# Four transformer layers on one core: masked attention reordered, query slots moved in four strided transfers, expert weights folded in float32

## The chip, the core and the metric

The kernel runs on one core of a Trainium2 chip. The core has five engines with their own instruction streams: TensorE (PE in the profile, with its weight loads as PEld), VectorE (DVE), ScalarE (ACT), GpSimd (POOL) and SyncE (SP), which only issues DMAs here. They work in order, each in its own stream, and meet through semaphores that the kernel writes by hand. The metric is the device time of one launch in microseconds.

## The reference, cut to what matters

A batch of 32 sequences, 128 tokens of 128 features each, goes through four gated residual layers. The change touches the third layer and the preparation of the weights of the first, third and fourth.

```python
x = x + tanh(g_xattn[0]) * xattn0(layernorm(x), ctx)   # 16 heads of 64, no mask
x = x + tanh(g_ffn[0])   * ffn0(layernorm(x))          # token shift, relu squared
x = x + tanh(g_xattn[1]) * xattn1(layernorm(x), ctx)   # 16 heads of 8, mask, biases
x = x + tanh(g_ffn[1])   * experts(layernorm(x))       # 8 experts, best 2, low-rank additions

# xattn1
scores = einsum('bhqd,bhkd->bhqk', q, k) / sqrt(8)
attn = softmax(where(mask == 0, -inf, scores))
x = einsum('bhqk,bhkd->bhqd', attn, v)                 # then @ Wo + bo

# experts: for each of W1, W3 (up) and W2 (down)
base = einsum('td,ehd->teh', xf, W)
low  = einsum('ter,ehr->teh', einsum('td,erd->ter', xf, A), B)   # rank 16
h = base + low + b
```

## The kernel before, in words

The program has five blocks, one after the other, with a meeting of all engines between them: the preparation, the attention without a mask, the token-shift layer, the masked attention, and the experts. Each block gives every engine one stream, written out by hand or as a loop over steps.

All products run in float16 pairs: a float32 value is kept as a high half and a low half (value minus high), and a product is three matmuls, high by high, high by low, low by high (`product`, lines 113 to 117, so the profile shows these three lines for nearly every matmul). ScalarE writes the high half from PSUM (`hi_...`, `take_hi`), VectorE the low half (`lo_...`, `take_lo`), and GpSimd the low half of the probabilities, which lie in SBUF (`pr_lo`, line 1350).

**Preparation.** SyncE and ScalarE issue all weight loads. The low-rank additions of the experts are folded into the weights once: up = W1 + B1 A1, for 3 matrices, in 12 "folds" of one PSUM bank each. Before the change a fold takes pairs: W is split into a high half (ScalarE, line 346 and 350) and a low half (GpSimd, line 405), A by ScalarE and VectorE (lines 348 and 432), B is turned by TensorE and then split; then five matmuls for each of 48 tiles (lines 517, 518, 115 to 117). The folded bank is split again (`take_hi` on ScalarE, line 333, `take_lo` on VectorE, line 420). VectorE has one stream for all that: splits, statistics of x (line 437), scaled weights (lines 463 and 466), the low halves of the folds, the bias of the masked attention.

**Masked attention.** The batch goes in 8 sets of 4 sequences; one sequence is a step. Each of 16 heads has 8 features only, so heads are packed in 4 groups of 4: group g lies in partitions 32g to 32g+31, and in slot i of `q_slots` only the head 4g+i of each group is kept, all else is zero. So one matmul of a slot gives the scores of four heads. SyncE fills the slots from `q_all` once for a set (`slots`, line 1327, one transfer a head) and the keys from `k_all` (`groups`, line 1336). Step b on TensorE (`run`, from line 1645): `scores` of b (lines 1599, 1608, 1614); `times_v` of the last group of b-1; `rough` scores of a = b+1 for slots 0 and 1 (lines 1586 and 1588, two PSUM banks in turn); `turn_o` of b-1 (line 1636); then `rough` 2 and 3, `times_v` of groups 0 to 2 of b, `output` of b-1 (lines 115 to 117 and 1642), `mask_scores` of a (line 1599), `turn_peaks` of a (line 1594), and one projection of a later set in each step. ScalarE takes two exponentials of each group from PSUM (lines 1392 and 1393). VectorE takes the largest rough score of each row, one reduction a slot (`maxima`, line 1469), and the normalisation, the low half, the residual and the statistics of b-1 (`norm` lines 1479 and 1482, `lo_o` 1487, `residual` 1492 and 1494), and the turned peaks (`clip_peaks`, line 1474). A product with v needs the exponentials (`c_exp`) and their low halves (`c_lo`); `turn_peaks` needs all four maxima (`c_max`); a projection needs the residual of b-1 (`c_res`), since it writes the same bank. GpSimd splits the probabilities of the four groups in order, and once for a set it computes the means and scales of the next layer norm, before the set's last step.

Of the kernel before, what the change touches and what calls it, by code (L numbers as in the profile page):

```python
# [31 lines left out]
P = 128  # L32
# [13 lines left out]
def gated_layers(nc, x, ctx, mask, g_xattn, g_ffn, wq0, wk0, wv0, wo0, w_r, w_k, w_v, mu_r, mu_k,  # L46
# [3 lines left out]
    with ExitStack() as whole:  # L50
# [24 lines left out]
        slot_of = sb("slot_of", [P, HG])  # L75
# [93 lines left out]
        with ExitStack() as prep:  # L169
# [11 lines left out]
            rows_s = stage_sb("rows_s", [NCOL, P])  # L181
            one_minus_mu = stage_sb("one_minus_mu", [P, 2])
# [8 lines left out]
            a1_s = stage_sb("a1_s", [R, E, P])  # L191
            a3_s = stage_sb("a3_s", [R, E, P])
            a2_s = stage_sb("a2_s", [R, E, C * P])
            bb1_s = stage_sb("bb1_s", [P, E * C, R])
            bb3_s = stage_sb("bb3_s", [P, E * C, R])
            bb2_s = stage_sb("bb2_s", [P, E, R])


            bb1_T = stage_sb("bb1_T", [P, 2, E * C, P], F16)
            bb3_T = stage_sb("bb3_T", [P, 2, E * C, P], F16)  # L200
            bb2_T = stage_sb("bb2_T", [P, 2, E, P], F16)
            a1_p = stage_sb("a1_p", [P, 2, E, P], F16)
            a3_p = stage_sb("a3_p", [P, 2, E, P], F16)
            a2_p = stage_sb("a2_p", [P, 2, E, C * P], F16)
            w1_p = stage_sb("w1_p", [P, 2, E * C, P], F16)
            w3_p = stage_sb("w3_p", [P, 2, E * C, P], F16)
            w2_p = stage_sb("w2_p", [P, 2, E, C * P], F16)
            ident16 = stage_sb("ident16", [P, P], F16)
# [6 lines left out]
            up_loaded = sem("up_loaded")  # L215
            SMALL, MATS, LORA, UP = 12 * 16, 7 * 16, 6 * 16, 3 * 16
# [8 lines left out]
            w_hi = sem("w_hi")  # L225
            a_hi = sem("a_hi")
            a_lo = sem("a_lo")
            w_lo = sem("w_lo")
# [11 lines left out]

            def turns():
# [4 lines left out]
                for src, dst, n in ((bb1_s, bb1_T, E * C), (bb3_s, bb3_T, E * C), (bb2_s, bb2_T, E)):  # L246
                    for q in range(n // 4):
                        yield ([src[:, c, :] for c in range(4 * q, 4 * q + 4)],
                               [flat(dst[0:R, w, 4 * q:4 * q + 4, :]) for w in range(2)])
                yield ([mix_s[:, c, :] for c in range(3)] + [wg_s[:, :]], mix_T[:, :])  # L250
                yield [rows_s[:, :]], cols[:, :]

            TURNS = list(turns())
            NT = len(TURNS)

            A_SPLITS = [(p[0:R], a[:, :, :]) for p, a in ((a1_p, a1_s), (a3_p, a3_s), (a2_p, a2_s))]
            W_SPLITS = [(p, w[:, :, :]) for p, w in ((w1_p, w1_s), (w3_p, w3_s), (w2_p, w2_s))]
            FOLDS = G + 3 * (E * C // 4)

            def fold_target(n, part):  # L260
                if n < G:
# [3 lines left out]
                which, q = divmod(n - G, E * C // 4)  # L265
                return (up1, up3, down)[which][:, part, 4 * q:4 * q + 4, :]


            MID = G + 2
            JOBS = ([("turn", n) for n in range(G)] + [("fold", n) for n in range(G)]  # L270
                    + [("turn", n) for n in range(G, NT - 2)] + [("fold", n) for n in range(G, MID)]
                    + [("turn", NT - 2), ("turn", NT - 1)] + [("fold", n) for n in range(MID, FOLDS)])
            PLACE = {job: at for at, job in enumerate(JOBS)}

            def has_lo(job):
                return job[0] == "fold" or isinstance(TURNS[job[1]][1], list)
# [3 lines left out]
            def parts(job):  # L280

                place = bank[PLACE[job] % 8]
                if job[0] == "fold":
                    return [fold_target(job[1], w) for w in range(2)], place[:, :].rearrange("p (c d) -> p c d", d=P)
                dst = TURNS[job[1]][1]
                dst = dst if isinstance(dst, list) else [dst]
                return dst, place[0:dst[0].shape[0], 0:dst[0].shape[1]]

            heads = stage_sb("heads", [P, H])
# [3 lines left out]
            def _(sp):  # L293
                sp.dma_start(wq0_s[:, :], wq0).then_inc(qk_loaded, 16)
                sp.dma_start(wk0_s[:, :], wk0).then_inc(qk_loaded, 16)
                sp.dma_start(bb1_s[:, :, :], bb1.rearrange("e (c p) r -> p (e c) r", p=P)).then_inc(lora_loaded, 16)
                sp.dma_start(bb3_s[:, :, :], bb3.rearrange("e (c p) r -> p (e c) r", p=P)).then_inc(lora_loaded, 16)
                sp.dma_start(bb2_s[:, :, :], bb2.rearrange("e d r -> d e r")).then_inc(lora_loaded, 16)
                sp.dma_start(a1_s[:, :, :], a1.rearrange("e r d -> r e d")).then_inc(lora_loaded, 16)
                sp.dma_start(a3_s[:, :, :], a3.rearrange("e r d -> r e d")).then_inc(lora_loaded, 16)  # L300
                sp.dma_start(a2_s[:, :, :], a2.rearrange("e r h -> r e h")).then_inc(lora_loaded, 16)
                sp.dma_start(w1_s[:, :, :], w1.rearrange("e (c p) d -> p (e c) d", p=P)).then_inc(up_loaded, 16)
                sp.dma_start(w3_s[:, :, :], w3.rearrange("e (c p) d -> p (e c) d", p=P)).then_inc(up_loaded, 16)
                sp.dma_start(w2_s[:, :, :], w2.rearrange("e d h -> d e h")).then_inc(up_loaded, 16)
# [1760 lines left out]
```

## Time and profile before

| what | us |
|---|---|
| median of 3 runs (1116.78 to 1122.09) | 1121.76 |
| the profiled execution | 1118.15 |
| its span | 1116.4 |
| outside the span, by difference | 1.75 |
| preparation, to the first instruction of the next block | 61.87 |
| masked attention, its first normalisation to its last statistics | 554.50 to 820.32 |

TensorE is busy for 967.7 us (87% of the span), VectorE 829.7, ScalarE 669.9, GpSimd 592.9. The profile's page splits the span into 40 slices; TensorE is at 9 tenths in most, and at 0 to 6 tenths in the first four and around the starts of the blocks. The granted TensorE clock is given as a share of full speed.

### The profile page before, as it was taken

How to read it: one execution, taken by the hardware profiler on the slowest of the kernel's cores; microseconds unless marked ns; L12 is line 12 of the kernel's file. 1: busy time of each engine (PE TensorE's matmuls, PEld its weight loads, DVE VectorE, ACT ScalarE, POOL GpSimd, SP SyncE). 2: the span in 40 equal slices, each digit the busy share in tenths (PEclk: the TensorE clock that was granted, in tenths of full speed). 3: DMA queues.
4: the chain of work that ended last, by engine and by line, in shares of the span. 5: the costliest groups of instructions: out<-in, count | busy, mean ns of one | idle time of the engine just before them, and what ended most of it. 6: DMA issues, size and time to landing. Idle time of an engine off the chain costs nothing. (4 is left out here: it accounts for less than half of the span.)

```text
span 1116.4 us, 34980 instructions
## 1 busy us (share of the span) xinstructions
PE 967.7 (87%) x12162; PEld 678.6 (61%) x12207; DVE 829.7 (74%) x2033; ACT 669.9 (60%) x1324; POOL 592.9 (53%) x878
## 2 busy tenths in 40 slices
PE   3559999999999999969349888898849999999997
PEld 3537877777777778747215544454426666666665
DVE  6968888888888888847437666776527777777775
ACT  4527767777677777636217666666526666666664
POOL 3844545555545555543506676677635555554554
PEclk9769999999999999988769999999859999999999
DMA  9230000000000000000000000000000000000000
GB/s 249 59 86 11 12 10 9 12 12 9 9 9 11 12 9 9 6 1 1 0 16 18 15 16 14 14 17 16 2 1 2 11 11 11 0 9 9 9 9 11
DMA packets 36915, 20.92 MB, mean 19 GB/s; under 512 B 20790, under 2 KB 32364, under 8 KB 36844
## 3 DMA queue, kind: packets, MB, share of 16 engines
q1 hardware_dynamic: 35228, 18.72, 7.1%
q10 hardware_dynamic: 1616, 1.25, 0.4%
q8 instruction: 46, 0.75, 0.3%
q14 instruction: 25, 0.20, 0.1%
HBM read 12.61 MB, written 2.10 MB: 13 GB/s over the span
## 5 line engine op out<-in xcount | busy, mean ns | idle before, releaser
L660 POOL TENSOR_TENSOR prob_lo<-prob,prob_hi 128x512 f16<-128x512 f32 x128 | 148.1, 1157 | 183.0 <-ACT prob_hi L699 183.0
L1781 POOL TENSOR_TENSOR g_s<-g,g_s 128x512 f16<-128x512 f32 x128 | 145.6, 1158 | 141.7 <-ACT g_s L1814 141.7
L1350 POOL TENSOR_TENSOR pr_lo<-pr,pr_hi 128x512 f16<-128x512 f32 x128 | 143.9, 1156 | 95.2 <-ACT pr_hi L1393 95.2
L1913 DVE SCALAR_TENSOR_TENSOR g<-bank,cols,silu 128x512 f32<-128x512 f32 x128 | 94.0, 747 | 42.9 <-ACT silu L1807 22.1
L698 ACT ACTIVATE prob<-bank 128x512 f32<-128x512 f32 x128 | 76.3, 596 | 81.1 <-PE bank L934 78.0
L1807 ACT ACTIVATE silu<-bank,cols 128x512 f32<-128x512 f32 x128 | 86.8, 684 | 59.8 <-PE bank L117 58.8
L1392 ACT ACTIVATE pr<-bank 128x512 f32<-128x512 f32 x128 | 80.5, 629 | 49.2 <-PE bank L1614 49.2
L115 PE MATMUL bank<-xcT,qk 128*128 128x128 f16 x512 | 95.6, 224 | 11.4 <-DVE v_s L782 7.6
L1814 ACT ACTIVATE g_s<-g 128x512 f16<-128x512 f32 x128 | 79.8, 628 | 33.1 <-DVE g L1913 21.2
L115 PE MATMUL bank<-zT,up 128*128 128x512 f16 x256 | 98.1, 383 | 0.0
L117 PE MATMUL bank<-zT,up 128*128 128x512 f16 x256 | 98.0, 383 | 0.0
L116 PE MATMUL bank<-zT,up 128*128 128x512 f16 x256 | 98.0, 383 | 0.0
L787 DVE TENSOR_REDUCE peak<-bank 128x4 f32<-128x512 f32 x128 | 87.5, 684 | 11.9 <-PE bank L914 11.9
L116 PE MATMUL bank<-xcT,qk 128*128 128x128 f16 x512 | 95.2, 223 | 0.0
L117 PE MATMUL bank<-xcT,qk 128*128 128x128 f16 x512 | 95.2, 223 | 0.0
L1469 DVE TENSOR_REDUCE peak_rows<-bank 128x4 bf16<-128x512 f32 x128 | 85.2, 686 | 11.0 <-PE bank L1588 10.9
L115 PE MATMUL bank<-down,g_s 128*128 128x128 f16 x512 | 89.2, 219 | 4.5 <-POOL g_s L1781 4.5
L1923 DVE SCALAR_TENSOR_TENSOR acc<-bank,gate,acc 128x128 f32<-128x128 f32 x256 | 72.1, 344 | 27.4 <-PE bank L117 26.7
L775 DVE TENSOR_TENSOR t_s<-bank,t_s 128x512 f16<-128x512 f32 x128 | 89.1, 713 | 3.7 <-ACT t_s L685 3.7
L116 PE MATMUL bank<-down,g_s 128*128 128x128 f16 x512 | 89.1, 219 | 0.0
L117 PE MATMUL bank<-down,g_s 128*128 128x128 f16 x512 | 89.1, 219 | 0.0
L685 ACT ACTIVATE t_s<-bank 128x512 f16<-128x512 f32 x128 | 77.7, 607 | 18.9 <-PE bank L117 18.9
(301 smaller groups left out, 3426.6 us busy)
## 6 DMA issues: line engine op xcount, KB each, us to landing
ctx_in<-ctx SPq DMA_DIRECT2D x32, 64.0 KB, 1.8
ctxT<-xcT SPq DMA_DIRECT2D x32, 64.0 KB, 2.0
q_slots<-q_all SPq DMA_DIRECT2D x128, 16.0 KB
x_out<-acc SPq DMA_DIRECT2D x8, 256.0 KB, 2.3
w_s<-L_ffn_W SPq DMA_DIRECT2D x1, 1024.0 KB, 10.3
k_groups<-k_all SPq DMA_DIRECT2D x32, 32.0 KB, 1.9
wq_s<-L_xattn_w_q SPq DMA_DIRECT2D x1, 512.0 KB, 4.1
wk_s<-L_xattn_w_k SPq DMA_DIRECT2D x1, 512.0 KB, 5.3
```

The lines of the kernel that those rows point to most:

```text
L115: pe.matmul(to, left[0], right[0], start=start, stop=False)
L116: pe.matmul(to, left[0], right[1], start=False, stop=False)
L117: return pe.matmul(to, left[1], right[0], start=False, stop=stop)
L660: pool.tensor_tensor(prob_lo[:, par, :], prob[:, par, :], prob_hi[:, par, :], ALU.subtract).then_inc(problo_done, 1)
L775: dve.tensor_tensor(t_s[:, par, 1, hs, :].rearrange("p h q -> p (h q)"), bank[1 + g % 2][:, :], t_s[:, par, 0, hs, :].rearrange("p h q -> ...
L787: dve.tensor_reduce(peak[:, HG * g:HG * g + HG], ROUGH[:, :].rearrange("p (h k) -> p h k", k=P), AX.X, ALU.max).then_inc(peak_done, 1)
L1350: pool.tensor_tensor(pr_lo[:, g, :], pr[:, g, :], pr_hi[:, g, :], ALU.subtract).then_inc(c_lo, 1)
L1392: act.activation(pr[:, g, :], SCORE1[g][:, :], ACT.Exp, scale=float(D1) ** -0.5)
L1469: dve.tensor_reduce(peak_rows[:, :, i], ROUGH1[i % 2][:, :].rearrange("p (g k) -> p g k", k=P), AX.X, ALU.max).then_inc(c_max, 1)
L1781: pool.tensor_tensor(g_s[:, e % 2, c, 1, :], g32[:, c, :], g_s[:, e % 2, c, 0, :], ALU.subtract).then_inc(g_lo, 1)
L1807: act.activation(silu[:, c, :], H1B[c][:, :], ACT.Silu, bias=b1_col[:, C * e + c:C * e + c + 1]).then_inc(silu_done, 1)
L1913: dve.scalar_tensor_tensor(out=g32[:, c, :], in0=H3B[c][:, :], scalar=b3_col[:, C * e + c:C * e + c + 1], in1=silu[:, c, :], op0=ALU.add, ...
```

## The change

Three things are changed. In the preparation the folds are done in float32: W, A and B are no longer split; W is turned by TensorE straight into the bank, and one float32 matmul of 16 rows adds the low-rank part. Four experts' A and B lie in the four 32-partition groups, so A comes in twelve transfers instead of three, and B is turned in 10 transposes instead of 40. The loads of A, B and W are issued last on SyncE instead of first. The features of Wq, Wk and their biases are put in another order (group, feature, slot), so that the heads of a slot lie in every fourth partition: the slots are then filled by four transfers with a partition step of four, instead of sixteen. In the masked step on TensorE the product with v of group 2 moves to the next step, ahead of that of group 3; `rough` 3 moves ahead of the product of group 0; `turn_peaks` moves ahead of the projection; on VectorE the last reduction moves ahead of the residual.

```diff
@@ preparation, SyncE
 sp.dma_start(wq0_s[:, :], wq0).then_inc(qk_loaded, 16)
 sp.dma_start(wk0_s[:, :], wk0).then_inc(qk_loaded, 16)
-sp.dma_start(bb1_s[:, :, :], bb1.rearrange("e (c p) r -> p (e c) r", p=P)).then_inc(lora_loaded, 16)
...
-sp.dma_start(w2_s[:, :, :], w2.rearrange("e d h -> d e h")).then_inc(up_loaded, 16)
 sp.dma_start(xs[:, :, :], x.rearrange("b s d -> s b d")).then_inc(x_loaded, 16)
...
+sp.wait_ge(padded, 1)
+sp.dma_start(bb1_s[:, :, 0:R], bb1.rearrange("e (c p) r -> p (e c) r", p=P)).then_inc(lora_loaded, 16)
...
+for q in range(4):
+    rows = slice(32 * q, 32 * q + R)
+    for to, a in ((a1_s, a1), (a3_s, a3)):
+        sp.dma_start(to[rows, :, :], a.rearrange("(j t) r d -> t r j d", t=2)[q // 2]).then_inc(lora_loaded, 16)
+    sp.dma_start(a2_s[rows, :, :], a2.rearrange("(j q) r h -> q r j h", q=4)[q]).then_inc(lora_loaded, 16)
+sp.dma_start(w1_s[:, :, :], w1.rearrange("e (c p) d -> p (e c) d", p=P)).then_inc(up_loaded[0], 16)
+sp.dma_start(w3_s[:, :, :], w3.rearrange("e (c p) d -> p (e c) d", p=P)).then_inc(up_loaded[1], 16)
+sp.dma_start(w2_s[:, :, :], w2.rearrange("e d h -> d e h")).then_inc(up_loaded[2], 16)
@@ preparation, GpSimd
-for n, (pair_, src) in enumerate(W_SPLITS):
-    pool.wait_ge(w_hi, n + 1)
-    pool.tensor_tensor(pair_[:, 1], src, pair_[:, 0], ALU.subtract).then_inc(w_lo, 1)
+pool.tensor_copy(rows_p[bq_bk, :].rearrange("p (g r i) -> p g r i", r=D1, i=HG), by_slot(rows_s[bq_bk, :]))\
+    .then_inc(rows_placed, 1)
+pool.tensor_copy(rows_s[bq_bk, :], rows_p[bq_bk, :]).then_inc(rows_placed, 1)
@@ preparation, TensorE
-        pe.matmul(where, w[0], ident16[:, :], start=True, stop=False)
-        pe.matmul(where, w[1], ident16[:, :], start=False, stop=False)
-        last = product(pe, where, a, bT, start=False)
+    for q in range(4):
+        for i in range(4):
+            to, w, _, _ = of(q, i)
+            pe.matmul(to, w, ident[:, :], start=(i == 0), stop=False, is_transpose=True)
+    for i in range(4):
+        for q in range(4):
+            to, _, a, bT = of(q, i)
+            last = pe.matmul(to, a, bT, start=False, stop=(i == 3))
+            if i == 3:
+                last.then_inc(filled, 1)
@@ masked attention, SyncE
-for h in range(H):
-    rows = slice(D1 * h, D1 * h + D1)
-    sp.dma_start(q_slots[rows, par, h % HG, :, :, :], q_all[rows, :, :, :])\
+for i in range(HG):
+    sp.dma_start(q_slots[i:P:HG, par, i, :, :, :], q_all[i:P:HG, :, :, :])\
       .then_inc(slots_loaded[par], 16)
@@ masked attention, VectorE
     maxima(a, 2)
+    maxima(a, 3)
 if before:
     residual(b - 1)
 if after:
-    maxima(a, 3)
     clip_peaks(a, (j + 1) % T)
@@ masked attention, TensorE
 scores(b, j, par)
 if before:
+    times_v(b - 1, pt, pb, 2)
     times_v(b - 1, pt, pb, 3)
...
     mask_scores(a, at, ap, 0)
     rough(a, at, ap, 2)
-times_v(b, j, par, 0)
-if after:
     mask_scores(a, at, ap, 1)
     rough(a, at, ap, 3)
+times_v(b, j, par, 0)
 if before:
     output(b - 1)
 times_v(b, j, par, 1)
 if after:
     mask_scores(a, at, ap, 2)
+    turn_peaks(a)
 if j == 0 and more >= 1:
     project_k(s + 1, b)
...
-if after:
-    turn_peaks(a)
-times_v(b, j, par, 2)
```

SyncE's stream in the preparation, before: `bb_s` is B, `a_s` is A, `w_s` is W of the experts, `xs` the input x.

```order
L294 DMA wq_s<-L_xattn_w_q 128x1024
L295 DMA wk_s<-L_xattn_w_k 128x1024
L296 DMA bb_s<-L_ffn_B 128x16x16
L297 DMA bb_s<-L_ffn_B 128x16x16
L298 DMA bb_s<-L_ffn_B 128x8x16
L299 DMA a_s<-L_ffn_A 16x8x128
L300 DMA a_s<-L_ffn_A 16x8x128
L301 DMA a_s<-L_ffn_A 16x8x256
L302 DMA w_s<-L_ffn_W 128x16x128
L303 DMA w_s<-L_ffn_W 128x16x128
L304 DMA w_s<-L_ffn_W 128x8x256
L305 DMA xs<-x 128x32x128
```

The same stream in the changed kernel, from the last of the small loads on; x stands third in it now, right behind wq and wk, and behind the rows shown come the other rows of A and at the very end the three of W.

```order
L304 DMA b_row<-L_ffn_b 8x128
L109 DMA ctx_in<-ctx 128x128 x2
L309 DMA bb_s<-L_ffn_B 128x16x16
L310 DMA bb_s<-L_ffn_B 128x16x16
L311 DMA bb_s<-L_ffn_B 128x8x16
L315 DMA a_s<-L_ffn_A 16x4x128 x2
L316 DMA a_s<-L_ffn_A 16x2x256
```

B, A and W have moved behind x, all small loads and the first contexts; the pair of rows for A stands four times. TensorE's stream in the middle of a masked step, before (`bank0` the turned output, `bank2` and `bank3` rough scores, `bank4` to `bank7` scores, `bank1` the product with v):

```order
L1636 MATMUL bank0<-ident,o1 128x128
L1599 MATMUL bank4<-ident4,hide 128x512
L1586 MATMUL bank2<-hide,ident4 128x512
L1588 MATMUL bank2<-k_groups,q_slots 128x512
L115 MATMUL bank1<-v1,pr_hi 128x9
L116 MATMUL bank1<-v1,pr_hi 128x9
L117 MATMUL bank1<-v1,pr_lo 128x9
```

The same place in the changed kernel:

```order
L1615 MATMUL bank0<-ident,o1 128x128
L1578 MATMUL bank4<-ident4,hide 128x512
L1565 MATMUL bank2<-hide,ident4 128x512
L1567 MATMUL bank2<-k_groups,q_slots 128x512
L1578 MATMUL bank5<-ident4,hide 128x512
L1565 MATMUL bank3<-hide,ident4 128x512
L1567 MATMUL bank3<-k_groups,q_slots 128x512
L114 MATMUL bank1<-v1,pr_hi 128x9
```

The product with v of group 0, twelve matmuls of which the first are shown, now stands behind the mask of `bank5` and the rough scores of the last slot. The end of a step with the projection of k, before:

```order
L1599 MATMUL bank6<-ident4,hide 128x512
L115 MATMUL bank0<-ctxT,att1 128x512
L116 MATMUL bank0<-ctxT,att1 128x512
L117 MATMUL bank0<-ctxT,att1 128x512
L1594 MATMUL bank2<-ident4,peak_rows 128x128
L115 MATMUL bank1<-v1,pr_hi 128x9
L116 MATMUL bank1<-v1,pr_hi 128x9
```

and in the changed kernel:

```order
L1578 MATMUL bank6<-ident4,hide 128x512
L1573 MATMUL bank2<-ident4,peak_rows 128x128
L114 MATMUL bank0<-ctxT,att1 128x512
L115 MATMUL bank0<-ctxT,att1 128x512
L116 MATMUL bank0<-ctxT,att1 128x512
L1578 MATMUL bank7<-ident4,hide 128x512
L1587 MATMUL bank4<-q_slots,k_all 128x512
```

The turn of the peaks stands ahead of the projection, and the product with v of group 2 is gone from behind it: the next step's mask and scores follow at once.

## Rows read from the trace of the kernel before

**Rows 1.** Timeline of the preparation: start, length, instruction, idle before it <-releaser.

```profile
25.87 1.91 ACT L346 ACTIVATE w_p<-w_s 128x2048 f16<-128x2048 f32 x1 [4.84 <-DMA w_s<-L_ffn_W]
...
28.75 11.50 DVE L432 TENSOR_TENSOR a_p<-a_s,a_p 16x1024 f16<-16x1024 f32 x3 [5.93 <-ACT a_p L348]
...
40.51 0.26 PE L517 MATMUL bank<-ident,w_p 128*128 128x128 f16 x1 [20.54 <-DVE a_p L432]
...
58.01 2.47 DVE L420 TENSOR_TENSOR down<-bank,down 128x512 f16<-128x512 f32 x4
...
61.87 0.35 DVE L758 TENSOR_SCALAR xn<-xs,mean,rstd 128x128 f32<-128x128 f32 x1 [0.33 <-PEq L169]
```

**Rows 2.** The SyncE queue's DMA issues in the preparation: start, length, destination.

```profile
6.29 4.39 SPq L298 DMA_DIRECT2D bb_s<-L_ffn_B  x1
...
11.82 0.43 SPq L301 DMA_DIRECT2D a_s<-L_ffn_A  x1
...
20.90 8.14 SPq L306 DMA_DIRECT2D wg_s<-L_ffn_Wg  x1
...
34.89 0.82 SPq L110 DMA_DIRECT2D ctx_in<-ctx  x2
```

**Rows 3.** Timeline of TensorE: transposes in float32 at the start and later.

```profile
8.47 1.91 PE L493 MATMUL bank<-ident,wk_s 128*128 128x128 f32 x8
...
15.45 4.53 PE L493 MATMUL bank<-ident,bb_s 128*16 128x128 f32 x40 [1.56 <-DMA a_s<-L_ffn_A]
```

**Rows 4.** Timeline around the first set of the masked attention: SyncE queue, TensorE.

```profile
561.34 11.34 SPq L1327 DMA_DIRECT2D q_slots<-q_all  x16
...
572.72 2.64 SPq L1336 DMA_DIRECT2D k_groups<-k_all  x4
...
576.79 0.59 PE L1586 MATMUL bank<-hide,ident 128*128 128x512 bf16 x1 [8.27 <-DMA k_groups<-k_all]
```

**Rows 5.** Waits of the masked attention: us in total, times, longest.

```profile
PEld bank L115 <- ACT pr_hi L1393: 29.2, 33, 2.2
...
PEld bank L1594 <- DVE peak_rows L1469: 15.7, 26, 1.1
```

**Rows 6.** Timeline of TensorE in one masked step outside the loop.

```profile
802.05 0.83 PE L1608 MATMUL bank<-q_slots,k_all 32*128 32x512 f16 x12
...
803.04 0.18 PE L115 MATMUL bank<-v,pr_hi 128*128 128x9 f16 x1
...
803.36 0.38 PE L1586 MATMUL bank<-hide,ident 128*128 128x512 bf16 x1
...
804.78 0.39 PE L1586 MATMUL bank<-hide,ident 128*128 128x512 bf16 x1 [0.28 <-DVE peak_rows L1469]
...
808.19 0.23 PE L1594 MATMUL bank<-ident,peak_rows 128*128 128x128 bf16 x1 [0.79 <-DVE peak_rows L1469]
...
808.90 0.39 PE L1608 MATMUL bank<-q_slots,k_all 32*128 32x512 f16 x4
```

**Rows 7.** Timeline of VectorE and GpSimd in the same step.

```profile
803.53 0.26 DVE L1479 RECIPROCAL inv<-bank 128x16 f32<-128x16 f32 x1 [1.63 <-PE bank L117]
...
804.03 1.29 DVE L1469 TENSOR_REDUCE peak_rows<-bank 128x4 bf16<-128x512 f32 x2
...
806.92 0.29 DVE L1492 TENSOR_TENSOR xs<-bank,xs 128x128 f32<-128x128 f32 x1 [0.63 <-PE bank L1642]
...
807.46 0.68 DVE L1469 TENSOR_REDUCE peak_rows<-bank 128x4 bf16<-128x512 f32 x1
...
804.29 4.49 POOL L1350 TENSOR_TENSOR pr_lo<-pr,pr_hi 128x512 f16<-128x512 f32 x4 [2.35 <-ACT pr_hi L1393]
```

**Rows 8.** Timeline of ScalarE: the turned output, first and last of five steps.

```profile
642.95 0.31 ACT L1398 ACTIVATE o1T<-bank 128x128 f16<-128x128 f32 x1
...
673.13 0.31 ACT L1398 ACTIVATE o1T<-bank 128x128 f16<-128x128 f32 x1
```

**Rows 9.** Timeline of TensorE in the loop: a projection of four transposes.

```profile
660.11 0.63 PE L1553 MATMUL bank<-ident,yn 128*128 128x128 f32 x4
```

More of the change, by code:

```diff
@@ L214, in gated_layers @@
             lora_loaded = sem("lora_loaded")
-            up_loaded = sem("up_loaded")
-            SMALL, MATS, LORA, UP = 12 * 16, 7 * 16, 6 * 16, 3 * 16
+            up_loaded = [sem(f"up_loaded{i}") for i in range(3)]
+            SMALL, MATS, LORA = 12 * 16, 7 * 16, (3 + 3 * 4) * 16
             ident_ready = sem("ident_ready")
@@ L264, in fold_target @@
                     return qk0[:, part, first:first + 2 * HG - 1:2, :]
-                which, q = divmod(n - G, E * C // 4)
-                return (up1, up3, down)[which][:, part, 4 * q:4 * q + 4, :]
-            MID = G + 2
+                which, q = divmod(n - G, 4)
+                if which < 2:
+                    return (up1, up3)[which][:, part, :, :].rearrange("p (j q) d -> p q j d", q=4)[:, q]
+                return down[:, part, :, :].rearrange("p (j q c) d -> p q j c d", q=4, c=C)[:, q]
             JOBS = ([("turn", n) for n in range(G)] + [("fold", n) for n in range(G)]
-                    + [("turn", n) for n in range(G, NT - 2)] + [("fold", n) for n in range(G, MID)]
-                    + [("turn", NT - 2), ("turn", NT - 1)] + [("fold", n) for n in range(MID, FOLDS)])
+                    + [("turn", n) for n in range(G, NT)] + [("fold", n) for n in range(G, FOLDS)])
             PLACE = {job: at for at, job in enumerate(JOBS)}
             def has_lo(job):
-                return job[0] == "fold" or isinstance(TURNS[job[1]][1], list)
+                return job[0] == "fold"
             LO_BEFORE = [sum(map(has_lo, JOBS[:at])) for at in range(len(JOBS) + 1)]
@@ L410, in _ @@
             def _(dve):
+                for t in (bb1_s, bb3_s, bb2_s):
+                    last = dve.memset(t[:, :, R:32], 0.0)
+                last.then_inc(padded, 1)
                 dve.wait_ge(ident_ready, 1)
@@ L438, in _ @@
                            .then_inc(stats_ready, 1)
-                for n in range(G, MID):
-                    take_lo(("fold", n))
                 dve.wait_ge(gain_ready, 1)
-                dve.wait_ge(taken_hi, PLACE["turn", NT - 1] + 1)
+                dve.wait_ge(taken_hi, PLACE["turn", ROWS] + 1)
                 dve.tensor_scalar(half_gain[:, :], gain[:, :], 0.5, None, ALU.mult).then_inc(scales_ready, 1)
@@ L446, in _ @@
                 dve.tensor_scalar(one_minus_mu[:, :], mu, -1.0, 1.0, ALU.mult, ALU.add).then_inc(scales_ready, 1)
[L447 to L450 removed]
+                dve.wait_ge(scales_ready, 3)
                 dve.wait_ge(vo_loaded, 32)
@@ L498, in fold @@
                         where = to[:, i * P:(i + 1) * P]
-                        if n < G:
-                            h = 2 * HG * (n // 2) + n % 2 + 2 * i
-                            rows = slice(D0 * (h % 2), D0 * (h % 2) + D0)
-                            last = pe.matmul(where, qT[rows, h // 2, :], kT[rows, h // 2, :], start=True, stop=True)
-                            continue
-                        which, q = divmod(n - G, E * C // 4)
-                        u = 4 * q + i
-                        e, c = divmod(u, C)
@@ L517, in fold @@
[L517 to L523 removed]
+                        h = 2 * HG * (n // 2) + n % 2 + 2 * i
+                        rows = slice(D0 * (h % 2), D0 * (h % 2) + D0)
@@ new lines, in fold, with fold_experts, of @@
+                        last = pe.matmul(where, qT[rows, h // 2, :], kT[rows, h // 2, :], start=True, stop=True)
+                    last.then_inc(filled, 1)
+                def fold_experts(which, places):
+                    def of(q, i):
+                        to = places[q][:, i * P:(i + 1) * P]
+                        rows = slice(32 * q, 32 * q + R)
+                        if which == 2:
+                            e, c = 4 * (i // C) + q, i % C
+                            return (to, w2_s[:, e, c * P:(c + 1) * P], a2_s[rows, i // C, c * P:(c + 1) * P],
+                                    bb2_T[rows, i // C, :])
+                        w, a, bT = ((w1_s, a1_s, bb1_T), (w3_s, a3_s, bb3_T))[which]
+                        return to, w[:, 4 * i + q, :], a[rows, i, :], bT[rows, i, :]
+                    for q in range(4):
[7 more added lines that the diff above has]
+                            if i == 3:
+                                last.then_inc(filled, 1)
@@ L524, in _, with free @@
+                def free(at):
                     if at >= 8:
```

161 lines of the change are left out of this document (59 added, 102 removed).

## The prediction

> **What bounds the kernel now.** I read the slices of the page first (they show the idle stretches at the start and around 560 us), then the timeline of these stretches, then the waits of the masked attention and one of its steps. The change touches two blocks: the preparation (the first 61.87 us) and the masked attention (554.50 to 820.32). The other blocks keep their instructions, and I take their time as it is.
>
> In the preparation the chain is seen in the timeline [rows 1]: the last of W has landed when ScalarE starts its split at 25.87; ScalarE splits W and A; VectorE's three subtractions for A stretch from 28.75 to 40.25, beside GpSimd's subtractions for W; only then TensorE, idle for 20.54 us, starts the folds at 40.51. The last low halves of the folds end at 60.48 (58.01 and 2.47), the bias follows on VectorE, and the next block starts at 61.87. So the loads are not the bound: 14.6 us lie between the last landing and the first fold, and they go into splitting.
>
> In the masked attention the first step waits for the slots. SyncE needs 11.34 us to issue 16 slot transfers and 2.64 for the keys behind them, and TensorE stands still for 8.27 us until 576.79 [rows 4]. After that a step is a closed chain. One step outside the loop starts its scores at 802.05 and the next at 808.90, a period of 6.85 [rows 6]. Within it TensorE waits twice: for the low half of the first group's probabilities (29.2 us over the block in 33 waits), and for the last reduction ahead of the turn of the peaks (15.7 in 26) [rows 5]. That reduction runs at 807.46, behind the residual at 806.92, which waits for the output product [rows 7]. In the loop four steps take 30.18 us, 7.55 each [rows 8]; there the addresses in registers add time.
>
> **The change, part by part.** The sum is made against the profiled execution, 1118.15 us (span 1116.4 and 1.75 outside). It is 3.6 below the median of 1121.76, which the runs shown (1116.78 to 1122.09) explain.
>
> *Preparation.* Gone: the splits of W and A with the wait of 20.54 us, 30 of 40 transposes of B, and three of the five matmuls of each of 48 tiles. What is late next is the load of W, now last in SyncE's queue. I follow that queue with the old lengths. In the old order the load behind x was held 8.14 us, till 29.04, and the small loads ended at 35.71, 6.7 later [rows 2]. In the new order x is third in the queue, issued by about 2; held likewise, the small loads begin at 10 to 12.5 and end at 17 to 19.5. The three loads of B come next. One of them held the queue for 4.39 us [rows 2], so 4 to 9 for all. Twelve loads of A at 0.43 each are 5.2. So W is issued between 26 and 34, which is also the range of the whole. Its three loads began behind the last of A, at 12.25 [rows 2], in the old order and had landed by 25.87, 13.6 us later; now they land by 40 to 48, of which I take 45, near the rows that held the queue. The folds of the first two matrices run while the third lands. Its fold is 16 transposes and 16 products of 16 rows. A float32 transpose took 0.24 us at the start and 0.11 later (8 in 1.91, 40 in 4.53) [rows 3], so 1.8 to 3.8 us, and as much again at most for the products. Behind it come four high and four low halves (2.47 us for four [rows 1]) and the bias, 1.4: about 8 us in all. The preparation ends near 53.5 instead of 61.5: **minus 8**. Bounds: with W at 40 and a fold of 3 us, minus 15; with W at 48 and everything in line (float32 products that do not overlap, at the slower pace) plus 3. Statistics of x, scaled weights and the layer norm run while B and A land; GpSimd's two copies of the reordered biases, of 128 columns, cost less than a subtraction of 512 (a quarter of 4.49 [rows 7]) and lie there too.
>
> *Slots.* Four transfers of 32 rows have the shape of the four transfers of the keys, 2.64 us for four [rows 4], except for the partition step, which no row shows. So the slots are issued by 564.0 and the keys by 566.6; from the end of the keys' issue to TensorE's start it took 1.4 us before, so it can go on at 568.1 or a little later (the keys wait for their own projection too). It has its own work till 568.5. **Minus 7.5**; bounds minus 4 (if the step makes an issue as long as 1.6 us) and minus 8.3, the whole wait. In the seven later sets the transfers lie beside 27 to 30 us of steps, as the sixteen did: nothing.
>
> *The step.* I count from the start of the scores, T, with the durations of [rows 6, 7]. Before: the product of group 3 at 0.99 (twelve matmuls, 0.32), the reciprocal at 1.48, the first two reductions to 3.27, rough 2 at 2.73, the first low half to 3.36 (2.24 and a quarter of 4.49), group 0 behind it, then rough 3, output, residual at 4.87, last reduction 5.41 to 6.09, turn of the peaks at 6.14, group 2, next scores at 6.85. After: two products from 0.99 to 1.63, so VectorE's chain moves by 0.32: reciprocal 1.80, first reductions to 3.59, rough 2 at 3.05, rough 3 at 3.70 (behind the second reduction). Group 0 at 4.13 no longer waits for 3.36, output at 4.45, group 1 to 4.99. The third and fourth reductions run 3.9 to 5.2 without the residual in front, the turn of the peaks at 5.25, the last mask at 5.36, the next scores at 5.65: 1.2 less. Most steps have a projection there, though, which was hidden in the wait for the last reduction and now waits for the residual (5.2 to 5.5): it takes 0.63 [rows 9], and the scores start at 6.4, **0.45 less**. What gives way next is VectorE's chain from group 3's product to the fourth reduction. GpSimd's last low half of a step ends at 6.73, so the two moved products find it done in the next step.
>
> 27 periods have a projection, 27 by 0.45 is 12.2; four have none, 4 by 1.2 is 4.8. Off goes the gain of the last period (1.2), because behind its low halves GpSimd's layer norm and the last step's low halves end the block in any case, and 0.2 in each of the seven periods in which that layer norm delays the first low half. That makes **minus 14**, one product more at the end included. Bounds: nothing (in the loop the registers, not the waits, set the pace), and minus 25, somewhat more than half of the two waits' 44.9.
>
> Sum: 8, 7.5 and 14 are 29.5, so 1118.15 becomes 1088.7, **1089 us**.
>
> **The rivals.** (a) *The steps do not get shorter.* For it: in the loop the period is 0.7 longer than outside for instructions with addresses in registers, which stay; VectorE's chain starts 0.32 later. Against: the wait for the low half shows in the loop too, in 33 waits. Then 8 and 7.5 remain: 1103. (b) *The loads are the new bound.* The short pieces of B alone in the queue, twelve loads of A, W last: the preparation ends at the bound of plus 3, and 1118 plus 3 less 21.5 is 1100. For it: the queue was held 8.14 us behind x. Against it: three loads of W landed within 13.6 us. The Trainium skill, "DMA: Bandwidth & Descriptors", section "Rules for kernel authors", says to issue a transfer early and wait for it late; by that rule moving W to the end is wrong and (b) holds. The trace bears it out in half: W landed early by 14.6 us and nothing came of it. (c) *Both*: 1118 plus 3 less 7.5 is 1114, no change. (d) *Slower*: a transfer with a partition step of four could be cut into short pieces. Its place is SyncE's queue, its point is when four slot transfers of a set take more than some 23 us (27 of steps, less 2.6 for the keys and 1.4 to land). A load of B with 2048 pieces of 64 bytes held the queue 4.39 us; a slot transfer cut the same way has 1024, 2.2 us, and is hidden; cut into single numbers it has 32,768, 70 us, 280 a set, and eight sets would add about 2000 us: 3100. Against: each row moved is one run of 2 KB on both sides.
>
> **How the numbers follow.** Forecast 0.75, (a) 0.11, (b) 0.08, (c) 0.03, (d) 0.03. The forecast's own range is 1075 to 1101; rivals (a) and (b) lie at its upper edge, and with some room for medians that lie 3 us above the profile the range is 1073 to 1107. A measurement of this kernel tells 0.5% from no change, 5.6 us. Faster: forecast, (a) and (b), 0.94; same: (c), 0.03; slower: (d), 0.03.
>
> **What would show it.** Right: x lands before 20 us, the first fold starts on W's landing and not on VectorE, the next block starts between 47 and 57; four slot issues take below 3.5 us and TensorE's wait for the keys is below 1.5; the waits for the low half nearly vanish, the fourth reduction stands ahead of the residual, four steps in the loop take about 28 us. Wrong: a first fold after 45 us; a wait of the product of groups 2 and 3 for GpSimd at the start of a step; a loop period still above 7.4; a projection that waits for the residual by over 0.5 us in every step.

## The result and the profile after

The changed kernel took 1088.78 us (median of 4 runs, 1087.76 to 1089.6), the kernel before 1120.61 in the same comparison: a ratio of 0.9721, 95% interval 0.9693 to 0.9748. The forecast was 1089. The time by block, in the two profiled executions (a block begins with its first layer norm on VectorE, the masked attention also ends with its last residual):

| block | before, us | after, us | difference | forecast |
|---|---|---|---|---|
| preparation | 61.87 | 49.93 | -11.9 | -8 |
| first attention, feed-forward | 492.6 | 492.5 | -0.1 | 0 |
| masked attention to its first rough product | 22.66 | 14.32 | -8.3 | -7.5 |
| the rest of the masked attention | 242.6 | 232.6 | -10.0 | -14 |
| experts | 296.7 | 296.5 | -0.2 | 0 |

The sum is 30.5, the forecast 29.5. No single term was met that well: two of the forecast's terms were too small and one too large, and behind the one too large stands a loss that the forecast did not have.

The preparation after, SyncE's queue first (start, length, destination; compare [rows 2]):

```profile
2.76 8.69 SPq L291 DMA_DIRECT2D wg_s<-L_ffn_Wg  x1
11.50 0.70 SPq L293 DMA_DIRECT2D gains_in<-g_xattn  x1
...
18.50 0.43 SPq L309 DMA_DIRECT2D bb_s<-L_ffn_B  x1
...
27.40 0.72 SPq L317 DMA_DIRECT2D w_s<-L_ffn_W  x1
28.57 1.66 SPq L318 DMA_DIRECT2D w_s<-L_ffn_W  x1
30.28 3.56 SPq L319 DMA_DIRECT2D w_s<-L_ffn_W  x1
```

The queue is held behind x as forecast, the small loads begin at 11.5, B at 18.5, and W at 27.4. By the same trace x landed 15.0 us behind its issue at 1.83, at 16.8, and the first and the last of W's three loads 6.4 and 11.4 behind theirs, at 33.8 and 41.7. Then TensorE's turn of B and its three folds (compare [rows 1]):

```profile
29.08 2.37 PE L466 MATMUL bank<-ident,bb_s 128*128 128x128 f32 x10 [8.23 <-DMA a_s<-L_ffn_A]
33.91 3.65 PE L492 MATMUL bank<-ident,w_s 128*128 128x128 f32 x16 [2.46 <-issue]
37.49 1.60 PE L496 MATMUL bank<-bb_T,a_s 16*128 16x128 f32 x32
39.02 1.97 PE L492 MATMUL bank<-ident,w_s 128*128 128x128 f32 x16
40.92 1.17 PE L496 MATMUL bank<-bb_T,a_s 16*128 16x128 f32 x32
42.37 1.94 PE L492 MATMUL bank<-ident,w_s 128*128 128x128 f32 x16 [0.28 <-DVE up L405]
```

VectorE's last low halves end the block, and the next one begins with the row `xn`:

```profile
46.06 2.48 DVE L405 TENSOR_TENSOR down<-bank,down 128x512 f16<-128x512 f32 x4 [0.84 <-ACT down L330]
...
49.93 0.35 DVE L738 TENSOR_SCALAR xn<-xs,mean,rstd 128x128 f32<-128x128 f32 x1 [0.33 <-PEq L168]
```

The first fold starts at 33.91, as the first load of W lands, and the folds then run to 45.4 with hardly a gap. The third fold, at 42.37, waits for VectorE to free a bank and no longer for W.

The slots and keys of the first set on SyncE's queue (compare [rows 4]):

```profile
549.28 2.42 SPq L1306 DMA_DIRECT2D q_slots<-q_all  x4
552.24 2.70 SPq L1315 DMA_DIRECT2D k_groups<-k_all  x4
```

TensorE after it, with the turn of the second set's input, the mask, and the first rough product:

```profile
555.37 1.09 PE L1532 MATMUL bank<-ident,yn 128*128 128x128 f32 x4 [1.64 <-DVE v L1441]
556.39 0.59 PE L1565 MATMUL bank<-hide,ident 128*128 128x512 bf16 x1
556.77 0.63 PE L1567 MATMUL bank<-k_groups,q_slots 128*128 128x512 f16 x1
```

Four strided issues take 2.42, and the mask and the first rough product (it counts from its row at 556.77, as from 577.16 before) start without any wait for the keys. One step outside the loop on TensorE, from scores to scores (compare [rows 6]):

```profile
771.71 0.83 PE L1587 MATMUL bank<-q_slots,k_all 32*128 32x512 f16 x12
...
774.74 0.39 PE L1565 MATMUL bank<-hide,ident 128*128 128x512 bf16 x1 [0.28 <-DVE peak_rows L1448]
...
775.40 0.38 PE L1565 MATMUL bank<-hide,ident 128*128 128x512 bf16 x1
...
776.88 0.22 PE L1573 MATMUL bank<-ident,peak_rows 128*128 128x128 bf16 x1
...
777.36 0.61 PE L1587 MATMUL bank<-q_slots,k_all 32*128 32x512 f16 x8
```

VectorE in the same step, from the reciprocal to the residual (compare [rows 7]):

```profile
773.49 0.26 DVE L1458 RECIPROCAL inv<-bank 128x16 f32<-128x16 f32 x1 [1.69 <-PE bank L116]
...
773.99 1.28 DVE L1448 TENSOR_REDUCE peak_rows<-bank 128x4 bf16<-128x512 f32 x2
...
775.39 1.34 DVE L1448 TENSOR_REDUCE peak_rows<-bank 128x4 bf16<-128x512 f32 x2
776.64 0.28 DVE L1471 TENSOR_TENSOR xs<-bank,xs 128x128 f32<-128x128 f32 x1
```

The step takes 5.65. Both last reductions run as a pair ahead of the residual, and the turn of the peaks at 776.88 waits for nothing. The waits of the masked attention (total, times, longest; compare [rows 5]):

```profile
PEld bank L1565 <- DVE peak_rows L1448: 20.2, 61, 1.1
PEld bank L1587 <- issue: 14.6, 35, 2.5
PEld bank L114 <- ACT pr_hi L1372: 12.1, 7, 3.1
...
PEld bank L1573 <- DVE peak_rows L1448: 1.7, 1, 1.7
```

The wait for the first probabilities is left in the seven periods with a layer norm only, the turn's wait is gone, and the rough products now wait for VectorE's reductions. One row was not expected: TensorE at the end of the loop's first turn,

```profile
642.32 0.38 PE L116 MATMUL bank<-yT,att 128*128 128x512 f16 x1
645.59 0.60 PE L1578 MATMUL bank<-ident,hide 128*128 128x512 bf16 x1 [2.89 <-issue]
646.12 1.03 PE L1587 MATMUL bank<-q_slots,k_all 32*128 32x512 f16 x5
648.74 1.04 PE L1587 MATMUL bank<-q_slots,k_all 32*128 32x512 f16 x7 [1.59 <-issue]
```

Here TensorE jumps back to the loop's start. It stands still for 2.89 us and, five matmuls on, for 1.59, and no engine releases it ("issue"). What follows runs at half the clock. By stretch (length, busy time of the five engines, PEclk, DMA share, GB/s):

```profile
638.00:642.70 4.70, 3.24 (x38) 1.51 (x38) 2.79 (x7) 2.29 (x6) 4.70 (x5) 0.99 0.00 0
642.70:645.60 2.90, 0.01 (x2) 0.02 (x1) 0.75 (x1) 0.69 (x1) 0.69 (x1) 0.50 0.06 20
645.60:650.00 4.40, 2.81 (x29) 1.20 (x29) 0.00 (x0) 0.00 (x0) 0.00 (x0) 0.50 0.16 54
650.00:652.80 2.80, 2.80 (x35) 1.58 (x31) 1.34 (x4) 2.06 (x4) 1.27 (x2) 0.50 0.02 6
652.80:656.00 3.20, 3.00 (x39) 1.90 (x39) 3.05 (x8) 2.23 (x5) 2.67 (x3) 1.00 0.00 0
```

The granted clock is 0.50 of 2.4 GHz, which is 1.2, for some 10 us from the standstill on, and full again at 652.8. The two periods around the jump, from the start of one step's scores to that of the next, take 11.23 and 10.27; the same periods of other sets in the loop are 7.98 and 6.55. That is 7 us lost, and in the kernel before the same jump left a gap of 0.58.

### The profile page after: what moved, and what is told of

It is laid out like the page before. It is cut to its first block and busy times, and to the rows that moved or that the text cites. A ratio compares the mean times of both kernels' runs of the same rounds, so it can differ in the third digit from the quotient of the medians.

```text
span 1085.9 us, 34607 instructions
## 1 busy us (share of the span) xinstructions
PE 959.2 (88%) x12049; PEld 672.9 (62%) x12081; DVE 812.5 (75%) x2017; ACT 657.4 (61%) x1313; POOL 579.8 (53%) x874
## 5 line engine op out<-in xcount | busy, mean ns | idle before, releaser
L114 PE MATMUL bank<-xcT,qk 128*128 128x128 f16 x512 | 95.4, 223 | 11.4 <-DVE v_s L762 7.6
L767 DVE TENSOR_REDUCE peak<-bank 128x4 f32<-128x512 f32 x128 | 87.5, 684 | 11.5 <-PE bank L894 11.5
## 6 DMA issues: line engine op xcount, KB each, us to landing
w_s<-L_ffn_W SPq DMA_DIRECT2D x1, 1024.0 KB, 11.4
```

The source lines that it names most:

```text
L114: pe.matmul(to, left[0], right[0], start=start, stop=False)
L767: dve.tensor_reduce(peak[:, HG * g:HG * g + HG], ROUGH[:, :].rearrange("p (h k) -> p h k", k=P), AX.X, ALU.max).then_inc(peak_done, 1)
```

## The experiments

"Preparation" is the start of the next block, "first to last scores" the time from the first step's scores to the last step's, and the gap at the jump is TensorE's idle time there; all are read from each kernel's profiled execution. "Loop at" is the place of the masked loop's first instruction in TensorE's program, a weight load and a matmul counted as two; in brackets its remainder by 256. The count takes a float32 product as one matmul, where the trace shows two, so places compare among the kernels with the new preparation; the place in the kernel before may be off by some. Ratios are to the kernel before, run beside it.

| kernel | median us | ratio (95%) | preparation | first to last scores | loop at | gap at the jump |
|---|---|---|---|---|---|---|
| before | 1116.7 to 1120.6 | 1 | 61.87 | 225.95 | 5055 (191) | 0.58 |
| after | 1088.78 | 0.9721 (0.9693-0.9748) | 49.93 | 214.53 | 4666 (58) | 4.48 |
| fold_only | 1105.98 | 0.9890 (0.9863-0.9918) | 50.47 | 224.74 | 4691 (83) | 0.55 |
| fold_slots | 1096.72 | 0.9812 (0.9781-0.9844) | 49.45 | 224.77 | 4691 (83) | 0.55 |
| fold_reorder | 1098.47 | 0.9824 (0.9796-0.9852) | 50.00 | 214.55 | 4666 (58) | 4.39 |
| unrolled | 1079.09 | 0.9651 (0.9624-0.9678) | 52.13 | 203.88 | none | 0 |
| pad13 | 1079.20 | 0.9662 (0.9646-0.9678) | 49.58 | 204.16 | 4692 (84) | 0 |
| pad128 | 1089.45 | 0.9766 (0.9744-0.9787) | 49.78 | 215.82 | 4922 (58) | 5.07 |
| peaks_back | 1089.43 | 0.9757 (0.9734-0.9780) | 49.79 | 216.06 | 4666 (58) | 4.90 |
| residual_first | 1107.46 | 0.9914 (0.9897-0.9930) | 52.35 | 234.01 | 4666 (58) | 4.42 |
| group2_back | 1090.43 | 0.9761 (0.9724-0.9798) | 50.34 | 214.23 | 4691 (83) | 0.43 |
| x_on_act | 1080.24 | 0.9679 (0.9655-0.9703) | 50.15 | 207.30 | 4692 (84) | 0 |
| w_on_act | 1085.39 | 0.9733 (0.9712-0.9754) | 55.89 | 205.81 | 4692 (84) | 0 |
| a_on_act | 1076.57 | 0.9639 (0.9616-0.9663) | 45.94 | 206.43 | 4692 (84) | 0 |

**The parts apart.** fold_only and fold_slots put TensorE's and VectorE's old order of the step back (the last part of the change undone); fold_only and fold_reorder put the 16 transfers back:

```
-   for i in range(HG):
-       sp.dma_start(q_slots[i:P:HG, par, i, ...], q_all[i:P:HG, ...])
+   for h in range(H):
+       rows = slice(D1 * h, D1 * h + D1)
+       sp.dma_start(q_slots[rows, par, h % HG, ...], q_all[rows, ...])
```

> Only the preparation is the new one; slot transfers (16, rows in the old order) and the masked step are as before. From the trace of the change the next block starts 11.9 us earlier. Theory (the three parts add up, and the later blocks keep their time): 1120.6 - 11.9 = 1108.7 us, masked attention 265 to 266 us. Rival (the 7 us that TensorE loses at the loop's jump back in the changed kernel come from where its instructions now lie, not from the new order of the step): the masked attention is 272 to 273 us here too, and the whole is 1115 to 1116.

> New preparation and four strided slot transfers, the masked step in the old order. Theory: 11.9 and 8.1 less than before, 1100.6 us; TensorE resumes at once when the keys land, and the loop's jump back costs under 1 us as before. Rival (the place of the instructions): 1107 to 1108, with the same stall of some 4.5 us idle and a half clock behind it.

> New preparation and the new order of the masked step, with the 16 slot transfers of before. Theory (the slots cost only the first step): 1088.8 + 8.1 = 1096.9 us, TensorE waits 8 us for the keys ahead of its first rough product and the later sets hide the 11.3 us of issue beside their steps. Rival (the shorter steps no longer hide 16 transfers and the keys, 14 us of issue a set): some us more in each of seven sets, 1100 to 1110.

The preparation alone is worth 1 - 0.9890, 12.3 us of 1117.5; the slots on top of it 0.0078, 8.7 us, and the order on top of both 0.0091, 10.2. In the other sequence the order adds 0.0066, 7.4 us, and the slots 0.0103, 11.5: the intervals (0.003, 3.3 us to either side) cover the difference, so within them the parts add up. The later sets do hide 16 transfers beside the shorter steps: from first to last scores 214.55 and 214.53. The first step waits as before without the strided transfers (first rough product 22.7 into the block, 14.3 with them). Of the stall these three say only that it comes with the new order. They leave open whether the order or the place brings it, since the loop begins at 4666 with the new order and at 4691 with the old one.

**The stall.** unrolled writes TensorE's two turns out (`run(1, ...)` to `run(4, ...)` in a plain loop of the program's text); pad13 and pad128 keep the loop and shift it:

```
+   for i in range(13):      # 128 in pad128
+       pe.matmul(MISC[:, 0:W], ident4[:, 0, :], ident4[:, 0, 0:W], start=True, stop=True)
    turn(0)
    project_q(0)
```

> The changed kernel with TensorE's masked loop (two turns of eight steps) written out; the other engines keep their loops. Theory (TensorE loses 7.0 us around the jump back, and the register addresses cost it 0.85 us per four steps, four times): 1088.8 - 7.0 - 3.4 = 1078.4 us, with no idle time by issue over 1 us in the masked steps. Rival 1 (the stall belongs to the jump alone, other engines set the loop's period): 1081 to 1082. Rival 2 (the stall is one of loading instructions that comes wherever new ones are needed, jump or not): 1086 to 1089, the stall at another step.

> The changed kernel with 13 tiny matmuls ahead of the masked attention, where TensorE idles: 26 instructions, so that its loop begins where it began in fold_only (4692nd instead of 4666th instruction of TensorE, counting a weight load and a matmul as two), in the new order. Theory (the stall at the jump back hangs on the order of the step, with shorter waits at its end): the stall of some 4.5 us idle and 7 us in all stays, 1088.8 us. Rival (it hangs on the place of the loop): it is gone, 1081.8 us.

> As pad13, with 128 tiny matmuls (256 instructions) instead of 13: the loop begins at TensorE's instruction 4922, 256 behind its place in the changed kernel. Theory (what counts is the place within blocks of 256 instructions, in which they are fetched): the stall of the jump back is there again, 1088 to 1089 us, the steps from first to last scores 214.5. Rival (any shift takes it away, or another period counts): 1079 us, 204.

pad13 answers the question: 13 matmuls more, and the kernel is faster, by 6.6 us by the ratios, 9.6 by the medians, 11.3 by the spans of the two profiles (1085.9 and 1074.6). TensorE at the same jump:

```profile
641.09 0.38 PE L116 MATMUL bank<-yT,att 128*128 128x512 f16 x1
641.30 0.38 PE L1578 MATMUL bank<-ident,hide 128*128 128x512 bf16 x1
641.61 0.83 PE L1587 MATMUL bank<-q_slots,k_all 32*128 32x512 f16 x12
```

My theory (the order of the step) fell, the rival held: the place decides. Shifted by 256 instructions the stall is back with 3.21 and 1.86 us. All five kernels whose loop begins at remainder 58 have it, with old and new details of the step; none of the others has. Between pad13 and the change lie 10.4 us from first to last scores. Of these, 7 lie around the jump, 1.6 in the periods of 8.59 and 7.48 from 669 on (7.99 and 6.46 in pad13) and 1.3 in those of 8.14 and 6.49 from 751 on (7.72 and 5.65). In both later places the clock fell again for some microseconds (0.61 granted from 677 to 681, 0.80 from 759.5 to 766). That is not shown to come from the jump: x_on_act, which has no stall, has two such falls too, and takes 207.30 from first to last scores. So what these runs lead back to the stall is the 7 us at the jump. unrolled has no jump there and no stall, and its loop steps take 26.9 per four against 27.4 in pad13: the register addresses cost 0.5 per four steps, not 0.85.

**Which edit shortens the step.** Each puts one edit of the order back:

```
 peaks_back:      turn_peaks(a) behind project_q(s + 2, b)
 residual_first:  maxima(a, 3) behind residual(b - 1)
 group2_back:     times_v(b, j, par, 2) at the end of its own step
```

> The changed kernel with the turn of the peaks behind the projection again. Theory (the projection waits for the residual, and the turn, its clipping on VectorE and the scores then follow in line): 0.4 us more in each of 27 steps with a projection, nothing in the four without: 1099 us. Rival (the turn waits for the last reduction anyway, as the projection does for the residual): no difference, 1088 to 1090.

> The changed kernel with VectorE's fourth reduction behind the residual again. Theory (the residual waits for the output product, 4.45 us into the step, so the fourth reduction ends at 5.9 instead of 5.2, and the turn of the peaks in front of the projection waits for it): 0.5 us more in each of 31 steps, 1104 us. Rival (the projection waits for the residual in any case, which now comes earlier by the reduction's 0.69): below 0.2 a step, 1089 to 1094.

> The changed kernel with the product of the third group at the end of its own step again, behind the turn of the peaks and the projection; masks, rough products, turn and reductions stand in the new order. Theory (GpSimd's low half of the third group is done 5.7 us into the step, so this product waits for it): 0.45 us more in steps without projection, 0.25 with: some 8 us, 1097 us. Rival (the low halves come in time): 1088 to 1090 or less, since VectorE's chain starts 0.32 us earlier. On the stall at the loop's jump back: if it hangs on the place of the loop, it is gone here too (the loop begins at instruction 4691), 7 us less in either case.

residual_first loses 19.5 us from first to last scores (234.01 against 214.53, both with the stall): without VectorE's edit the rest of the reorder is worth nothing (fold_slots, with the whole old order and no stall, takes 224.77). The theory held, with 0.63 a step where 0.5 was expected. VectorE in one of its steps:

```profile
789.26 0.69 DVE L1448 TENSOR_REDUCE peak_rows<-bank 128x4 bf16<-128x512 f32 x1
790.42 0.29 DVE L1471 TENSOR_TENSOR xs<-bank,xs 128x128 f32<-128x128 f32 x1 [0.47 <-PE bank L1621]
790.75 0.29 DVE L1473 BATCH_NORM_STATS2 stat<-xs 128x6 f32<-128x128 f32 x1
790.96 0.68 DVE L1448 TENSOR_REDUCE peak_rows<-bank 128x4 bf16<-128x512 f32 x1
791.97 0.29 DVE L1453 TENSOR_SCALAR peak1T<-bank 128x128 bf16<-128x128 f32 x1 [0.33 <-PE bank L1573]
```

The residual's wait and its two instructions stand between the third reduction and the fourth, 1 us in all, and the turn of the peaks waits for the fourth. group2_back must be held against pad13, since it has no stall: it takes 10.1 us longer from first to last scores, and 9 net of a shorter end. Its waits (PE, total, times):

```profile
PE bank L114 <- POOL pr_lo L1329: 7.7, 21, 0.7
PE bank L114 <- ACT pr_hi L1372: 7.5, 7, 2.5
```

TensorE at the end of a step without a projection, whose scores began at 766.32:

```profile
772.09 0.17 PE L114 MATMUL bank<-v,pr_hi 128*128 128x9 f16 x1 [0.38 <-POOL pr_lo L1329]
...
772.70 0.83 PE L1587 MATMUL bank<-q_slots,k_all 32*128 32x512 f16 x12
```

The products with v wait for GpSimd's low halves 21 times, 7.7 us in all, where the change has 10 such waits of 4.7 us. The theory held, but that wait is only part of the loss: in the step shown the moved product waits 0.38 and then itself takes 0.3 between the turn of the peaks and the next scores, and the period is 6.38 instead of 5.65. The median hides the loss, because it and the missing stall cancel. peaks_back lost 1.5 us from first to last scores, 0.05 a step: the rival held, and that edit carries next to nothing.

**The loads.** Built on pad13: x, W or A issued from ScalarE's queue instead of SyncE's (the lines with `act.` for `sp.`; x and W behind wo at the start, A behind the first four folds):

```
-   sp.dma_start(to[rows, :, :], a.rearrange(...)[q // 2]).then_inc(lora_loaded, 16)
+   act.dma_start(to[rows, :, :], a.rearrange(...)[q // 2]).then_inc(lora_loaded, 16)
```

> pad13 with the load of x as the last of ScalarE's queue, so that SyncE's queue is no longer held for 8.7 us behind it. Theory (the folds of the preparation start with the loads of A and W): W issued from 18.5 us on instead of 27.4, the first fold at 26 instead of 33.9, the next block at 44 instead of 49.6: 1079.2 - 5.5 = 1073.7 us. Rival 1 (the transfers share one rate, and W lands hardly earlier): the first fold at 31 to 33, 1077 to 1079. Rival 2 (x lands late, and VectorE's statistics, scaling and GpSimd's 9 us of layer norm behind it become the bound): the next block at 50 or later, 1079 to 1083.

> pad13 with W's three loads last in ScalarE's queue instead of SyncE's, x where it was. Theory (the first fold waits for A, not for W): W lands before 29 us as in the kernel before, the first fold starts when B is turned, 32.2 us, 1.7 earlier, and the second and third follow as TensorE frees the banks: 1077 us. Rival (W is what the folds wait for): 5 us or more less, 1074. Rival 2 (W ahead of the small loads takes their rate, as in the kernel before): A lands later, the first fold at 34 to 38, 1079 to 1083.

> pad13 with the 12 loads of A issued from ScalarE's queue at 14 us, where ScalarE idles, instead of SyncE's; W then stands directly behind B. Theory (the folds wait for W's first load, which lands some 6.4 us behind its issue): 12 issues of 0.43 gone, W issued at 21.7 instead of 27.6, B turned at 25 instead of 29.3, the first fold at 28 to 29 instead of 34.1, the next block at 44 instead of 49.6: 1079.2 - 5.5 = 1073.7 us. Rival 1 (the loads share one rate, W lands no earlier): the first fold at 32 to 34, 1077 to 1079. Rival 2 (ScalarE's issues hold up the high halves and the turned rows, and with them VectorE's scaling): the next block at 50 or later, 1079 to 1082.

With x on ScalarE's queue SyncE's queue was held all the same, now at B, and W was issued no earlier. SyncE's queue in x_on_act:

```profile
11.87 8.78 SPq L309 DMA_DIRECT2D bb_s<-L_ffn_B  x1
...
27.89 0.88 SPq L316 DMA_DIRECT2D w_s<-L_ffn_W  x1
```

With W on ScalarE's queue ScalarE itself was held for 16 us and its copies came late. SyncE's queue was held at B too (5.61 and 4.18), so A landed at 36.4, and the first fold, with W long landed, started at 39.45 behind the turn of B. That is slower than the theory and both rivals had it. ScalarE's queue in w_on_act:

```profile
4.66 11.94 ACTq L325 DMA_DIRECT2D w_s<-L_ffn_W  x1
16.64 4.15 ACTq L326 DMA_DIRECT2D w_s<-L_ffn_W  x1
```

A's small transfers did fit on ScalarE's queue: W is issued at 23.59, the first fold starts at 30.10, the next block at 45.94, which is 3.6 us earlier than in pad13, where 5.6 was expected. From W's issue to the first fold it is 6.5 here, 6.5 in the change, 6.4 in pad13 and 6.7 in x_on_act, and in each of the four the fold starts within 0.1 us of the landing of W's first load: there the folds wait for that load. a_on_act has the lowest median, but its interval overlaps that of pad13, so the order of these two is not shown. In the profile its masked attention took 3.8 us longer than pad13's, 2.3 of it from first to last scores, with a fall of the clock there (0.83 granted from 606 to 616, where pad13 had 1.00); why the clock falls in one and not in the other stays open.

## Why the prediction was right

The total was right, and each of its three mechanisms was shown by a run of its own. Two of the three sizes were not, and the closeness of 1089 to 1088.78 is partly luck: the preparation and the order of the step were worth more than forecast, and a stall and falls of the clock that were not forecast took nearly as much back.

- *Preparation.* Right: the queue held behind x, the small loads from 11.5 to 18.5, W issued at 27.4 (between 26 and 34), the first fold on W's landing (33.91 and 33.82), a third fold of 3.1 us (its 16 products stand as 32 matmuls in the trace, 1.17 us) and 7.6 from its start to the end (8 forecast). The term that was mis-sized is W's landing, "of which I take 45": the third load landed at 41.7, because B and A took 8.9 us of issue (18.50 to 27.40) where I had 9 to 14; from W's first issue to its last landing it took 14.3, near the 13.6 of before. So the term is 11.9 instead of 8, inside its bounds. The same preparation ended between 49.45 and 52.35 in the other kernels that have it, so this term is known to 3 us.
- *Slots.* Right: four issues in 2.42, and the wait of 8.27 is gone as a whole, where I left 0.8 of it.
- *The step.* The walk holds to a tenth: reciprocal at 1.78 (1.80 forecast), rough 2 at 3.03 (3.05), rough 3 at 3.69 (3.70), turn of the peaks at 5.17 (5.25), next scores at 5.65 (5.65). Steps with a projection took 6.1 to 6.3 outside the loop, where 6.4 was forecast, and in the loop four steps took 27.5 (ScalarE, 597.46 to 625.00) where about 28 was forecast. The 30.18 that stood before [rows 8] was misread: it spans the loop's jump back at 669.16, and the next four steps took 29.7 (673.13 to 702.81). Without the stall the order is worth 20.6 us from first to last scores (fold_slots 224.77, pad13 204.16) less 1.2 at the end, so 19.4 instead of 14. The mis-sized term is "0.45 less" per step with a projection: it was 0.5 to 1.0 in three of four, and the fourth, with the layer norm, gained next to nothing. VectorE's chain, forecast as the new limit, is now the longest of TensorE's waits in the block (20.2 us for the reductions).
- *What the sum lacked.* 7 us of these 19.4 were given back at the jump, and some 3 more went with the later falls of the clock. I took the loop's extra 0.7 per step for addresses in registers alone. Part of it was the jump and part the layer norm's step, which the one step outside the loop does not have; unrolled puts the addresses at 0.5 per four steps. No row of before spoke of a jump whose price hangs on its place. Rival (a), steps that do not get shorter, fell by the periods of the steps, though half of their gain was lost in the end.
- *The rivals.* (b) and (c) fell: the loads are the new bound of the preparation, as (b) says, and yet it ends 11.9 us earlier. The rule cited there from the Trainium skill, "DMA: Bandwidth & Descriptors", section "Rules for kernel authors", to issue a transfer early and wait for it late, agrees with a_on_act, where W issued 4.0 earlier than in pad13 ends the block 3.6 earlier. It does not agree with w_on_act, where W issued at 3.36 held the queue of an engine that was needed and the block ended at 55.89, 6.3 later than in pad13. (d) fell with 2.42 us for four transfers.

## What to carry to other kernels

Look at the chain between two starts of the same step and move off it what only waits (here one residual, 0.6 us a step, without which the reorder was worth nothing). After any change of an engine's instruction count look at the jumps of its loops for idle time that no engine ends ("issue" in the profile): shift the loop by a few instructions, or write it out, before judging the change. Where work waits for a load, look at when it is issued and find what holds the queue ahead of it. Here moving the small transfers helped (a_on_act), and moving the large ones did not (x_on_act, w_on_act).

## What the hardware showed that was not expected

A jump back over some 1730 instructions of TensorE left a gap of at most 0.58 us at remainders 83, 84 and 191. At remainder 58 it cost 4.4 to 5.1 us of standstill, plus some 10 us at half clock behind it, in all five kernels. The loops differ by three instructions in length at most, so a start at remainder 58 goes with an end at 254 or 255, and these runs cannot tell which of the two counts. That instructions were loaded after the jump shows in the DMA queues. In the changed kernel from the jump to the end of the loop's second turn, 642 to 705 (packets, MB, share):

```profile
q8 instruction: 9, 0.15, 1.0%
```

In pad13 (634 to 697) and in the kernel before (663 to 729) the queue has no row from before the jump to the end of the second turn. Over the whole execution it moves 45 packets in pad13 and 54 in the change. So where the jump is cheap the second turn runs without a single load, and where it is not the loop is loaded again, and the loads go on for the whole turn. The Trainium skill, "Runtime: NRT & Kernel Launch", section "Instruction fetch mechanics", says that instructions are fetched in blocks of 256, one after the other, and that a taken branch whose target lies outside the current window of two blocks has to wait for its fetch. The blocks agree with the return of the stall after exactly 256 instructions, and the wait with the five kernels at remainder 58. A window of two blocks does not agree with the other kernels, which jump back over some 1730 instructions without a packet. How the place decides, the runs leave open.

Moving a load to another queue did not take the hold away: SyncE's queue was held 8.69 us behind x, and 8.78 at B once x was gone, and ScalarE's queue 11.94 with W in it.
